# One transformer layer on eight cores: the causal mask of two head pairs moved to GpSimd, the products with V regrouped

### What does this kernel compute?

```python
x = x + _layernorm(attn(_layernorm(x)), axis=-1)     # B, S, HID = 2, 512, 512; 32 heads of 16, 8 KV heads
x = x + _layernorm(ffn(_layernorm(x)), axis=-1)
# attn, after projections and RoPE (qg has the 4 query heads of each KV head):
scores = jnp.einsum('bkgqd,bkvd->bkgqv', qg, k) * (1.0 / np.sqrt(HD))
causal = jnp.tril(jnp.ones((q_len, q_len), dtype=bool))
scores = jnp.where(causal[None, None, None], scores, jnp.finfo(jnp.float32).min)
probs = jax.nn.softmax(scores.astype(jnp.float32), axis=-1)
out = jnp.einsum('bkgqv,bkvd->bkgqd', probs, v)
# ... out @ Wo.T; ffn: silu(gate) * up with ternary weights, truncated to int8, down, truncated to int8
```

### What was edited?

- Pairs 0 and 1 lose their mask products in S. GpSimd sets their upper triangles to zero after the exponential, with eight `affine_select` instructions of 128x256, four between its pieces 11 and 12 and four between 13 and 14; a fourth pause, for the fourth split, stands before piece 14.
- All four V steps of the first half form one block after the last S of pair 2, and wait for all eight selects; the transposes of the last maxima stand after the first of them. ScalarE copies these maxima after the last exponential of pair 2.
- The second half of V has a PSUM bank of its own (7, shared with the maxima's transposes), and no longer waits for ScalarE to copy the first half out of bank 0. ScalarE copies that one after the last exponential of pair 3.
- ScalarE rounds gu10 after the copy of the last maxima (before: within pair 2), gu11 after the copy of the first half; it also takes the rounding of wd3 over from VectorE, ahead of its copy of the second half.
- In the maxima, unit 1 of pairs 1 to 3 is masked by TensorE and reduced plainly, as more of the units already were.
- Keys are taken at positions shifted by 3 - c instead of permuted within blocks of four, so that one triangle serves every core; the few rows ahead of position 0 get a zero in V and in the block of ones. This adds one 128-column copy and one 128x1 multiplication on GpSimd.

```diff
-T_COSK, ..., T_MASK, T_CAP, T_EYE, T_END = np.cumsum([0, TB * HD, TB * HD, HD, HD, P, P, P]).tolist()
+T_COSK, ..., T_MASK, T_CAP, T_VALID, T_EYE, T_END = np.cumsum([0, TB * HD, TB * HD, HD, HD, P, P, HD, P]).tolist()
-CAPPED = 2
+SELECTED, CAPPED = (0, 1), 2
-S_BANK, PV_BANK, T_BANK = (4, 5, 6), 0, 7
+S_BANK, PV_BANK, T_BANK = (4, 5, 6), (0, 7), 7
-PE_MASKED = [u for u in range(NPAIR * PU) if u % PU >= (2 if u >= PU else 4)]
+PE_MASKED = [u for u in range(NPAIR * PU) if u % PU >= (1 if u >= PU else 4)]
...
-        ATTENTION += [("T", j + 1)] * (i == T_AFTER)
-        ATTENTION += [("V", 0, 0), ("V", 0, 1)] * (j == 2 and i == 2) + [("V", 0, 2), ("V", 0, 3)] * (j == 2 and i == 5)
+        ATTENTION += [("T", j + 1)] * (i == T_AFTER and j < 2)
+        ATTENTION += [("V", 0, 0), ("T", 3), ("V", 0, 1), ("V", 0, 2), ("V", 0, 3)] * (j == 2 and i == SU - 1)
...
-PAUSES = (6, 9, 12)
+PAUSES = (6, 9, 12, 14)
+SELECTS = {11: [(0, 0), (0, 1), (0, 2), (0, 3)], 13: [(1, 0), (1, 1), (1, 2), (1, 3)]}
-BETWEEN = {(2, 2): "gu10", (3, 5): "gu11"}
+BETWEEN = {(2, 5): "gu10"}
 SCALAR = [("T", 0), ("H", "gu03")]
 for j in range(NPAIR):
     for i in range(SU):
-        SCALAR += [("E", j, i)] + ([("H", BETWEEN[j, i])] if (j, i) in BETWEEN else [])
-        SCALAR += [("T", j + 1)] * (i == T_AFTER and j < 3) + [("O", 0)] * ((j, i) == (3, 3))
-SCALAR += [("O", 1)]
+        SCALAR += [("E", j, i)] + [("T", 3)] * ((j, i) == (2, SU - 1)) + ([("H", BETWEEN[j, i])] if (j, i) in BETWEEN else [])
+        SCALAR += [("T", j + 1)] * (i == T_AFTER and j < 2)
+SCALAR += [("O", 0), ("H", "gu11"), ("H", "wd3"), ("O", 1)]
...
+            def select_probs(j, kb):
+                half, pair = divmod(j, 2)
+                pool.wait_ge(exp_done, j * SU + 2 * min(kb, 2) + 2)
+                p = probs_of(half, kb)[:, 2 * pair:2 * pair + 2, 0:P].rearrange("p e (h q) -> p e h q", q=QB)
+                pool.affine_select(p, p, [[0, 2], [0, G], [SHARE, QB]], ALU.is_ge, 0.0, base=SHARE - 1,
+                                   channel_multiplier=-1).then_inc(probs_masked, 1)
...
                     cols = slice(o, o + PIECE)
                     ins = pool.tensor_tensor(lo[:, cols], raw[:, cols], hi[:, cols], ALU.subtract)
-                ins.then_inc(w_lo[name], 1)
+                    if o == raw.shape[1] - PIECE:
+                        ins.then_inc(w_lo[name], 1)
+                    for j, kb in SELECTS.get(done, ()):
+                        select_probs(j, kb)
...
-                    high("wd3")
                     copy_oT(0, 1)
...
             def times_v(half, kb):
-                pe.wait_ge(exp_done, (2 * half + 1) * SU + 2 * min(kb, 2) + 2)
-                if half == CAPPED // 2:
-                    pe.wait_ge(probs_capped, kb + 1)
-                if kb == 0:
-                    pe.wait_ge(*((pv_copied, 1) if half else (v_copied, TB)))
+                if (half, kb) == (0, 0):
+                    pe.wait_ge(probs_masked, TB * len(SELECTED))
+                    pe.wait_ge(v_copied, TB)
+                if (half, kb) == (1, 0):
+                    pe.wait_ge(exp_done, 3 * SU + 4)
+                    pe.wait_ge(probs_capped, 2)
+                    pe.wait_ge(mt_copied, NPAIR)
+                if (half, kb) == (1, 2):
+                    pe.wait_ge(exp_done, NPAIR * SU)
+                    pe.wait_ge(probs_capped, TB)
```

More of the change, by code:

```diff
@@ L63 @@
 SCALE = 1.0 / np.sqrt(HD)
-T_COSK, T_SINK, T_COSQ, T_SINQ, T_MASK, T_CAP, T_EYE, T_END = np.cumsum([0, TB * HD, TB * HD, HD, HD, P, P, P]).tolist()
+T_COSK, T_SINK, T_COSQ, T_SINQ, T_MASK, T_CAP, T_VALID, T_EYE, T_END = np.cumsum([0, TB * HD, TB * HD, HD, HD, P, P, HD, P]).tolist()
 ROPE = [("K", 0), ("K", 1), ("Q", 0), ("Q", 1)]
@@ L206, in layer_kernel @@
         gate_scale, _ = place("gate_scale", [P, 1], F32)
+        v_scale, _ = place("v_scale", [P, 1], F32)
         minus_mean, _ = place("minus_mean", [P, 1], F32)
@@ L227, in layer_kernel @@
         k_psum, q_psum, v_psum, v_copied = sem("k_psum"), sem("q_psum"), sem("v_psum"), sem("v_copied")
-        first_rstd = sem("first_rstd")
+        first_rstd, valid_ready = sem("first_rstd"), sem("valid_ready")
         rope_done, hi_stacked = sem("rope_done"), sem("hi_stacked")
@@ L236, in layer_kernel @@
         pv_psum, pv_copied, pvt_psum = sem("pv_psum"), sem("pv_copied"), sem("pvt_psum")
-        probs_capped, o_ready = sem("probs_capped"), sem("o_ready")
+        probs_masked, probs_capped, o_ready = sem("probs_masked"), sem("probs_capped"), sem("o_ready")
         ot_psum, ot_copied = sem("ot_psum"), [sem(f"ot_copied{i}") for i in range(2)]
@@ L344, in _ @@
             pool.memset(q3[:, :, MROW:LAST].bitcast(F32), 0.0).then_inc(pads_ready, 1)
-            pool.memset(vone[:, :, :, HD:2 * HD], 1.0).then_inc(pads_ready, 1)
+            pool.memset(vone[:, 1:TB, :, HD:2 * HD], 1.0).then_inc(pads_ready, 1)
             for j in range(2):
@@ L352, in _ @@
             pool.tensor_copy(maskb, tab[:, T_MASK:T_CAP]).then_inc(masks_ready, 1)
+            pool.tensor_copy(vone[:, 0, :, HD:2 * HD], tab[:, T_VALID:T_EYE].unsqueeze(1).broadcast_to([P, NKV, HD])).then_inc(valid_ready, 1)
             for t in range(TB):
@@ L357, in _ @@
             pool.wait_ge(masks_ready, 3)
+            pool.wait_ge(valid_ready, 1)
             for n, (rows, value) in enumerate(((slice(MROW, MROW + MROWS), 1.0), (slice(MROW, MROW + 2), 0.0))):
@@ L362, in _ @@
             pool.wait_ge(pads_ready, 8)
+            pool.wait_ge(first_rstd, 1)
+            pool.tensor_tensor(v_scale[:, :], rstd[:, 0:1], tab[:, T_VALID:T_VALID + 1], ALU.mult).then_inc(valid_ready, 1)
             for i in range(2):
@@ L466, in _ @@
             act.wait_ge(first_rstd, 1)
+            act.wait_ge(valid_ready, 2)
             for t in range(TB):
+                factor = rstd[:, t:t + 1] if t else v_scale[:, :]
                 act.activation(vone[:, t, :, 0:HD], ps[:, V_BANK, t * P:(t + 1) * P].rearrange("p (g d) -> p g d", d=HD),
-                               ACT.Copy, scale=rstd[:, t:t + 1]).then_inc(v_copied, 1)
+                               ACT.Copy, scale=factor).then_inc(v_copied, 1)
             copy_qT(3)
@@ L494, in _ @@
                     act.wait_ge(pv_psum, TB * (half + 1))
-                    act.activation(pv_sb[half][:, :], bank(PV_BANK), ACT.Copy).then_inc(pv_copied, 1)
+                    act.activation(pv_sb[half][:, :], bank(PV_BANK[half]), ACT.Copy).then_inc(pv_copied, 1)
             copy_oT(0)
@@ L682, in cap_probs @@
                 p = probs_of(half, kb)[:, 2 * pair:2 * pair + 2, 0:P]
-                dve.tensor_tensor(p, p, tab[:, T_CAP:T_EYE].unsqueeze(1).broadcast_to([P, 2, P]),
+                dve.tensor_tensor(p, p, tab[:, T_CAP:T_VALID].unsqueeze(1).broadcast_to([P, 2, P]),
                                   ALU.min).then_inc(probs_capped, 1)
@@ L883, in _ @@
                     k_transposes(0)
-                project(q_psum, ps[:, Q_BANK[i], 0:D // 2], lambda k: xT[:, k, 0:S:SHARE], wq, WIDE[i])
+                project(q_psum, ps[:, Q_BANK[i], 0:D // 2], lambda k: xT[:, k, SHARE - 1:S:SHARE], wq, WIDE[i])
             k_transposes(1)
@@ L943, in score_products @@
                     ins = pe.matmul(dst, kT[:, j, e, kb * P:(kb + 1) * P], src, start=(kb < TB - 1),
-                                    stop=(j == CAPPED and kb == PARTS[part][-1]), skip_group_check=True)
-                if j == CAPPED:
+                                    stop=(j in (*SELECTED, CAPPED) and kb == PARTS[part][-1]), skip_group_check=True)
+                if j in (*SELECTED, CAPPED):
                     ins.then_inc(score_psum, 1)
             def score_mask(j, i):
-                if j == CAPPED:
+                if j in (*SELECTED, CAPPED):
                     return
@@ L957, in times_v @@
             def times_v(half, kb):
-                pe.wait_ge(exp_done, (2 * half + 1) * SU + 2 * min(kb, 2) + 2)
-                if half == CAPPED // 2:
-                    pe.wait_ge(probs_capped, kb + 1)
-                if kb == 0:
-                    pe.wait_ge(*((pv_copied, 1) if half else (v_copied, TB)))
+                if (half, kb) == (0, 0):
[8 more added lines that the diff above has]
+                    pe.wait_ge(probs_capped, TB)
                 for i in range(HALF):
                     g = half * HALF + i
-                    ins = pe.matmul(ps[2 * HD * i:2 * HD * (i + 1), PV_BANK, kb * P:S], vone[:, kb, g, :],
+                    ins = pe.matmul(ps[2 * HD * i:2 * HD * (i + 1), PV_BANK[half], kb * P:S], vone[:, kb, g, :],
                                     probs_of(half, kb)[:, i, :], start=(kb == 0), stop=(kb == TB - 1),
@@ L1115, in rope_tables, with positions @@
     return np.cos(emb).astype(np.float32), (np.sin(emb) * sign[None, :]).astype(np.float32)
-def classes(c):
-    return [c] + [i for i in range(SHARE) if i != c]
+def positions(c):
+    return np.maximum(np.arange(S) - (SHARE - 1 - c), 0)
 def constant_tables(c):
```

(10 more changed lines are left out.)

### What does the profiler show before the change?

How to read it: one execution, slowest core, us unless ns; L and a number is a source line. 1 busy time by engine, 2 the same in 40 slices (tenths; PEclk the granted TensorE clock), 3 DMA queues, 4 the chain that set the end, 5 groups by cost and what they waited for, 6 DMA issues and landing times.

```text
span 84.8 us, 1383 instructions; the slowest of 8 cores (83.9 to 84.8 us)
## 1 busy us (share of the span) xinstructions
PE 73.3 (86%) x482; PEld 55.5 (65%) x482; DVE 69.8 (82%) x164; ACT 52.5 (62%) x91; POOL 35.6 (42%) x48
## 2 busy tenths in 40 slices
PE   3981989999879999999998979999999999999300
PEld 1340979999679657675555457746888889999200
DVE  4656892979989899898999885799999979972990
ACT  6023653319999999999889458945991329208130
POOL 7960169420875448193596591000896000000000
PEclk9999999999999999999999999999999999999995
DMA  0989989999999999999700000000000000000003
GB/s 16 241 112 334 339 302 335 332 348 336 336 321 313 348 359 351 345 344 326 276 11 0 0 0 8 0 0 0 0 0 0 0 0 0 0 8 0 0 0 124
DMA packets 2742, 13.08 MB, mean 154 GB/s; under 512 B 304, under 2 KB 816, under 8 KB 1712
## 3 DMA queue, kind: packets, MB, share of 16 engines
q1 hardware_dynamic: 2592, 12.86, 47.4%
q10 hardware_dynamic: 144, 0.13, 0.4%
HBM read 12.73 MB, written 0.26 MB: 153 GB/s over the span
## 4 chain that ended last, share of the span: by engine, by line
PE 62%; DVE 18%; DMA 6%; ACT 6%; issue 3%; SPq 1%; DVEq 0%
PE ps L1059 18%; PE ps L816 7%; DMA x<-first 6%; PE ps L943 6%; PE ps L909 5%; PE ps L1075 5%; PE ps L967 5%; PE ps L989 4%; PE ps L811 3%; PE ps L859 3%; ACT probs L490 2%; PE ps L1018 2%; DVE kT L618 2%; DVE rope_sum L602 2%; PE ps L977 1%
## 5 line engine op out<-in xcount | busy, mean ns | idle before, releaser
L377 POOL TENSOR_TENSOR gul<-gu_raw,guh 128x256 fp32r<-128x256 f32 x24 | 19.9, 858 | 13.9 <-ACT guh L423 8.7
L490 ACT ACTIVATE probs<-ps 128x384 f32<-128x384 f32 (+1 forms) x24 | 11.5, 533 | 0.9 <-PE ps L943 0.2
L943 PE MATMUL ps<-qT,kT 128*128 128x256 f32 (+2 forms) x32 | 10.3, 385 | 0.0
L909 PE MATMUL ps<-kT,qT 128*128 128x512 f32 (+2 forms) x24 | 8.7, 387 | 0.8 <-ACT qT L437 0.7
L386 POOL TENSOR_TENSOR wdl<-wd_raw,wdh 128x256 fp32r<-128x256 f32 x4 | 5.4, 1371 | 8.4 <-DVE gate_scale L743 8.4
L859 PE MATMUL ps<-warm 128*128 128x512 bf16 x23 | 7.0, 451 | 1.3 <-POOL warm L338 1.3
L647 DVE TENSOR_REDUCE mx<-ps 128x1 f32<-128x384 f32 (+2 forms) x14 | 7.3, 553 | 0.7 <-PE ps L921 0.7
L1059 PE MATMUL ps<-gul,x2h 128*128 128x512 f32 (+1 forms) x24 | 6.9, 368 | 0.0
L394 ACT ACTIVATE sd<-mv,epsc 128x1 f32<-128x1 f32 x8 | 2.2, 291 | 7.2 <-DVE mv L564 7.2
L653 DVE CUSTOM_DVE_ANT_0 ps<-ps,mask_wide 128x512 f32<-128x512 f32 (+1 forms) x10 | 6.4, 690 | 0.2 <-PE ps L909 0.2
L423 ACT ACTIVATE guh<-gu_raw 128x1024 fp32r<-128x1024 f32 x6 | 6.4, 1070 | 0.0
(11 more groups left out here) (127 smaller groups left out, 189.5 us busy)
## 6 DMA issues: line engine op xcount, KB each, us to landing
gu_raw<-gu SPq DMA_DIRECT2D x4, 1024.0 KB, 15.8
wd_raw<-wd SPq DMA_DIRECT2D x1, 2816.0 KB, 16.3
gu_raw<-gu SPq DMA_DIRECT2D x1, 1408.0 KB, 25.7
x<-first SPq DMA_DIRECT2D x4, 256.0 KB, 5.6
wq<-wq SPq DMA_DIRECT2D x1, 1024.0 KB, 9.1
wo_raw<-wo SPq DMA_DIRECT2D x1, 1024.0 KB, 22.8
wk<-first SPq DMA_DIRECT2D x1, 256.0 KB, 5.6
own<-own SPq DMA_DIRECT2D x1, 256.0 KB, 9.7
```

What stands on the lines that cost most here:

```text
L377: ins = pool.tensor_tensor(lo[:, cols], raw[:, cols], hi[:, cols], ALU.subtract)
L490: act.activation(probs[half][:, 2 * pair + e, o:end], ps[:, S_BANK[n % len(S_BANK)], 0:end - o], ACT.Exp, scale=float(SCALE)).then_inc(exp ...
L909: ins = pe.matmul(blocks(max_bank(u), n * len(heads)).rearrange("p (e k) q -> p e k q", k=n), qT[:, j, qb * P:(qb + 1) * P], kT[:, j, head ...
L943: ins = pe.matmul(dst, kT[:, j, e, kb * P:(kb + 1) * P], src, start=(kb < TB - 1), stop=(j == CAPPED and kb == PARTS[part][-1]), skip_grou ...
```

### How long did it take before?

| | us |
|---|---|
| median of 3 runs | 86.93 |
| lowest run | 86.88 |
| the profiled execution, its own time | 87.0 |
| its span, slowest core (all cores 83.9 to 84.8) | 84.8 |
| PE busy | 73.3 (86%) |
| DVE busy | 69.8 (82%) |
| ACT busy | 52.5 (62%) |
| POOL busy | 35.6 (42%) |

### What was expected?

It took ScalarE to set the pace as much as TensorE, with attention's end on the path: 0.50 us saved by the own bank, capped by ScalarE's later copy, made 0.3 to 0.6 us off, hence 86.4 us, range 85.7 to 87.9.

### What happened to the run time?

New time over old: 1.0128, so slower.

The changed kernel took 88.37 us (median of six runs, 87.52 to 88.62) against 87.05 us: a ratio of 1.0128, with a 95% interval of 1.0096 to 1.016. It is slower, within the 2% that the forecast called "the same", but outside the forecast range and on the other side. The ratios here compare fast executions alone, measured beside runs of the kernel before, so they differ a little from the quotient of two medians; slow ones of 110.91 us (kernel before), 94.89 and 88.42 us (two of its 21 runs beside the experiments, median 87.23 us) and 95.51 us (gap filled) are left out of them.

What follows compares the result with a forecast made beforehand.

Steps and rivals of the forecast that it cites:

- the same: Whole kernel: a time within 2% of the kernel before, given a chance of 0.76.
- forecast range: Whole kernel: a time of 85.7 to 87.9 us, around the predicted 86.4 us.
- Everything behind (Wo, FFN) is unchanged: After attention: Wo and FFN stay as they were, so the 0.3 to 0.6 us gain reaches the end.
- The copy of V's second half as the cap on the gain: End of attention: ScalarE's copy, behind gu11 (1.12 us) and wd3, ends at most half a microsecond earlier, capping the gain.
- ScalarE sets the pace, so nearly all of the 1.1 us of mask products is lost: From 30 to 48 us: exponentials about 0.5 us each limit as TensorE does; 1.1 us less TensorE work gains almost nothing.
- these gaps may close or move: ScalarE's order up to V's second half: same work, and its gaps of 0.4 us might close or move.
- A PSUM bank of its own for V's second half, 0.50 us: End of attention: V's second half no longer waits for the shared bank's copy, taking 0.50 us off the path.
- The selects' price: GpSimd: estimated 0.5 us for a select of 256 columns; four fit before V starts near 40.3 us.
- The feared way to the slower side: Selects of 0.9 us or more delay V and pair 3 by 2 to 3 us, giving about 89 us.

Runs made afterwards that it cites:

- gap filled: Six dummy products put on TensorE ahead of the transposes of half 0, against the changed kernel; 87.6 us, ratio 1.0036.

### Why was the prediction wrong?

**The main cause.** The change brought TensorE 0.42 us earlier to the transposes of the denominators of the first half of attention (pairs 0 and 1), but VectorE, whose reciprocal of them comes next, could not follow. It rounds wd0, a slice of the FFN's down weights, first; that waits for a load that landed at 43.6 to 45.1 us. Then it had two cappings (0.7 to 1.8 us for both) and the remainder of wd0 (1.75 us, on one core 2.29) still to do. The reciprocal came 0.56 us later than in the kernel before, and TensorE stood still for 1.3 to 1.7 us instead of 0.4. With the remainder alone given to GpSimd the kernel took 86.3 us (ratio 0.9888), and with the cappings alone put ahead of the load's wait 86.43 us (0.9907), against 88.37 us (1.0128).

**Why VectorE came later, and not only no earlier.** What it had to do between the load and the reciprocal was the same in both kernels. On the mean of the cores the load landed 0.45 us later, counted from the first maximum (19.3 to 20.6 us before, 19.3 to 21.2 after; whether that is scatter is open), and the two cappings behind it took 1.56 us instead of 1.08, while the wait of up to 0.24 us that VectorE had had was used up. The cappings are longer because GpSimd now works beside them. ScalarE's rounding of gu10 had moved behind its copy of the last maxima and ended 2.2 us later, and GpSimd's pieces of gu10 wait for it. On core 1, GpSimd and then VectorE in the kernel before:

```profile
40.47 4.68 POOL L377 TENSOR_TENSOR gul<-gu_raw,guh 128x256 fp32r<-128x256 f32 x4 [2.30 <-ACT guh L423]
44.48 1.28 DVE L683 TENSOR_TENSOR probs<-probs,tab 128x256 f32<-128x256 f32 x2
```

and in the changed kernel:

```profile
42.77 3.71 POOL L392 TENSOR_TENSOR gul<-gu_raw,guh 128x256 fp32r<-128x256 f32 x4 [1.91 <-ACT guh L441]
44.94 1.82 DVE L703 TENSOR_TENSOR probs<-probs,tab 128x256 f32<-128x256 f32 x2
```

In the profiles of all six kernels a capping that began while GpSimd was working took 0.95 us, any other 0.41. No run moved GpSimd's pieces alone, so this share of the delay, about 0.5 us, is read from the traces and not tested.

**The second part of the loss is TensorE's clock.** In the profiled run the core with the longest standstill, 1.72 us, worked for about 1.4 us more and then had a granted clock of 0.55 from 51 to 54 us, and of 0.50, the lower of its two levels, 1.2 GHz, from 51.4 to 54.6 us; four Wo products took 1.84 us instead of 1.13. Four of six runs had one such slow core (86.4 to 86.7 us, mean clock 0.974 or less), and the slowest core makes the time. With the standstill filled by dummy products, and VectorE as late as in the changed kernel, the kernel took 87.6 us (ratio 1.0036), so the clock cost about 0.8 of the 1.1 us by which the kernel was slower. What is left, 0.3 us, is less than the 0.56 us by which the reciprocal is late, as the time outside of the slowest span was 0.2 to 0.3 us shorter than in the kernel before. The Trainium skill, page TensorE: Matmul & The Clock Gate, section What's actually happening, says that the clock has these two levels and drops to the lower one after idleness; the trace agrees in the levels and in that the standstill came first. It also shows that a standstill did not suffice: the seven other cores, with 1.3 to 1.6 us, kept a granted clock of 1.00.

**"Everything behind (Wo, FFN) is unchanged": this step failed.** The forecast added up what TensorE and ScalarE gain up to ScalarE's copy of the second half of V, 0.3 to 0.6 us, and passed it on in full: it put the next engine in the chain at nothing, and a clock drop too. VectorE was not free. Its timeline in the kernel before, on the slowest core:

```profile
45.22 1.28 DVE L683 TENSOR_TENSOR probs<-probs,tab 128x256 f32<-128x256 f32 x2
46.42 1.75 DVE L672 TENSOR_TENSOR wdl<-wd_raw,wdh 128x1536 fp32r<-128x1536 f32 x1
48.40 0.26 DVE L706 RECIPROCAL rden<-ps 128x16 f32<-128x16 f32 x1 [0.23 <-PE ps L811]
```

Ahead of this reciprocal VectorE had waited 0.23 us for TensorE, and 0.22 to 0.24 us on four more cores. On core 0, as on 2 and 5, its timeline shows no wait there (0.1 us or less), and it had been held until 44.41 us by the load:

```profile
44.41 0.96 DVE L676 CAST wdh<-wd_raw 128x1536 fp32r<-128x1536 f32 x1 [1.17 <-DMA wd_raw<-wd]
45.28 0.75 DVE L683 TENSOR_TENSOR probs<-probs,tab 128x256 f32<-128x256 f32 x2
...
47.75 0.26 DVE L706 RECIPROCAL rden<-ps 128x16 f32<-128x16 f32 x1
```

So the slack on this engine was 0 to 0.24 us, less than the 0.3 to 0.6 us that was forecast as gain, and it could be read before the change was made.

**The copy of V's second half as the cap on the gain: it did not bind.** The forecast feared that ScalarE would come late to this copy, as it now rounds gu11 and wd3 ahead of it. It did both and waited 0.17 us for TensorE even so. The cap was VectorE.

**ScalarE sets the pace, so nearly all of the 1.1 us of mask products is lost: wrong.** Six exponentials took 3.29 us in the kernel before and 2.62 us after. Their mean duration is nearly the same over the whole kernel, 533 and 535 ns, but they can start 0.43 us apart, overlapping a little; the 0.56 us between starts in the kernel before was TensorE's pace. ScalarE's timeline in the kernel before shows no idle time in it:

```profile
33.80 3.29 ACT L490 ACTIVATE probs<-ps 128x384 f32<-128x384 f32 x6
```

With the mask products put back on TensorE the six took 3.36 us, and V's second half started 0.71 us later. The selects are thus the part of this change that gains. The grouping, to judge by ScalarE's waits, takes some of it back (no run left it out): ScalarE waits 0.98 us for the transposes of the last maxima, which stand behind the first V step, and 0.26 us for the first score of pair 3; before, its gaps there were 0.25 and 0.20 us. The forecast had said that these gaps may close or move; they grew.

**A PSUM bank of its own for V's second half, 0.50 us: right as a mechanism, not measured alone.** V's second half no longer waits for the copy of 0.50 us out of the shared bank. The lead at its start was 0.42 us, inside the forecast 0.3 to 0.6 us, but by luck: without the selects the same place was 0.29 us behind the kernel before, so the rest of the change, own bank and grouping included, lost there, and the mask products, forecast as worth almost nothing, made the lead. What the own bank alone is worth was not tried.

**The selects' price: nearly right.** Four took 1.65 us, 0.41 us each, against an estimate of 0.5 us. The feared way to the slower side, selects so slow that V waits for them, did not come; the way that came was not named.

### What carries over to other kernels?

Before counting a gain upstream, look at the engine that takes over next, and ask how long it had waited there: with its own work unchanged, what it had waited is all it can give, and a wait for a load ahead of that in its program order does not get shorter when another engine gets faster. Work without a hurry (weights for a later stage) that stands in order between such a wait and a hurried instruction is the first thing to move. When work of GpSimd moves, see what VectorE does at its new place. A group of instructions without idle time is not proof that the engine sets the pace, as durations may overlap: compare the distance of the starts with a stretch where the engine is known to be full. And when a change opens a new standstill of TensorE, count what may follow at the lower clock too: one core of eight is enough.

### What did the runs show of the hardware?

- A standstill of 1.72 us of TensorE, after waits that were short for 20 us, was followed on one core of the profiled run by a granted clock of 0.50; the seven others, with 1.3 to 1.6 us, kept 1.00. The same kernel ran at 87.5 or at 88.3 to 88.6 us. Without the selects standstills of 1.3 to 1.4 us on six cores brought no drop.
- VectorE's instructions on SBUF took longer when they began while GpSimd was working. In the profiles of the six kernels, eight cores each, the 82 cappings (128x256, two inputs in SBUF) that began so took 0.95 or 0.96 us and the 110 others 0.41 or 0.42, eight of these with GpSimd starting during them. The remainder of wd0 kept its 1.75 us when GpSimd began after it and took 2.17 to 2.29 us when GpSimd was already at work. The rounding of 1,024 columns took 0.69 us with GpSimd idle (kernel before) and 1.23 us beside two of GpSimd's pieces (after). The Trainium skill, page GPSIMD Engine Reference, section Specifications, says that GpSimd shares its SBUF interfaces with VectorE, with contention for VectorE instructions in a mode that uses two ports or with two SBUF inputs; the trace agrees for those with two inputs, 0.95 against 0.41 us, and shows a rounding, which has one input, slowed too.
- An `affine_select` of 128x256 on GpSimd in place took 0.41 us, four in a row in 1.65 us; a two-input piece of the same size took 0.70 us (four in 2.81 us, kernel before) to 0.83 us (mean of 24, after).
